# A gated cross-attention and FFN layer, rebuilt by tiles of 128 rows in strict order

## The chip, the cores and the metric

The kernel runs on all 8 cores of one Trainium2 chip. Each core computes one batch element; nothing is shared between them. The metric is the device time of the slowest core in microseconds (us). Engines are named as in the profile: PE (TensorE matmul), PEld (its weight loads), DVE (VectorE), ACT (ScalarE), POOL (GpSimd), SP (SyncE, which here only issues DMAs).

## The reference

```python
# x: (8, 256, 512), ctx: (8, 256, 512), all float32; one batch element a core
def attn(X, E):                       # 32 query heads of 16, 8 key/value groups
    q, k, v = X @ Wq.T + bq, E @ Wk.T + bk, E @ Wv.T + bv
    s = einsum(q, k) / 4              # 32 heads x 256 x 256
    s = where(mask, -inf, s); s = where(padding, -inf, s)
    return (softmax(s) @ v) @ Wo.T + bo
def ffn(h):                           # inner width 1536, weights rounded to fp8
    g = silu((h @ gate8) * gate_scale); u = (h @ up8) * up_scale
    return ((g * u) @ down8) * down_scale
x = x + tanh(g_xattn) * attn(layernorm(x), ctx)
x = x + tanh(g_ffn) * ffn(layernorm(x))
```

## The kernel before, in words

Every engine runs one list of named pieces, written out by hand: `PE_ORDER`, `ACT_ORDER`, `DVE_ORDER`, `POOL_ORDER` (lines 66 to 93). The lists are in program order; semaphores alone hold the engines together, and a piece that waits holds all that is behind it on its engine. SP's list is plain code (lines 280 to 308).

Numbers that need more than half precision are split in two float16 parts, `_h` (written by ACT, with the scale) and `_l` (the rest, written by DVE or POOL), and a product is three matmuls (`three`). The pieces:

- `stats1`, `ln1`, `power1`, `xT`, `xh`, `xl`: layernorm of x, transposed by PE, split. `ch`, `cl`: the context, split. `wk`, `wv`, `wq`, `wo`: the weights, split. DVE writes the low parts of Wk, Wv and the four chunks of Wq (L499 to L507), POOL those of Wo in two steps, a multiply (L322) and a subtraction (L325).
- `k`, `q`, `v`: the projections. `q` n is chunk n of 128 features for all 256 rows: 12 matmuls of 256 columns.
- `spread`: PE copies heads by matmuls with a 0/1 matrix (`sel`) so that a head's high and low parts lie in one strip of 64 partitions; 12 rounds of 4 matmuls through two banks (`oub`), each copied out by ACT (one by DVE).
- `maxima` n (L696, L548): for group g and row tile t, PE computes 4 heads' scores (128 rows by 256 keys), DVE adds the mask and takes the row maxima, 4 passes a piece, 64 in all. `mrow` (L704) transposes the maxima of two groups, `nm` (ACT, two passes) and `nm` (DVE) write minus the maximum as two float16 rows, and SP puts them into the strips of `qs` with four small DMAs (`put_rows`, L277), four times in all.
- `scores` n (L717, L721), 16 units: for group g and key tile kt, all 256 query rows. Two matmuls of 512 columns lay the mask into two PSUM banks (`scb`, in the second half of the stage `mxb` in turn with it), four of 256 columns add the scores. `exp` (ACT, L432) is one pass of 1024 elements. `weighted` n (L732) multiplies by v, four heads in four column groups of the array, in float32, four matmuls of 256 columns (two instructions each).
- For every two groups: `un` (ACT), `denT` (four transposes, L741), `atT` (DVE: reciprocal L566 and product L569), `attT` (two transposes, L747), `ath`, `atl` (split), `out` (six matmuls of 512 columns, L757, into `oub`).
- `x2`, `stats2`, `power2` (POOL), `ln2`, `x2T`, `h2h`, `h2l`, for row tile 0 and then 1: the residual, its layernorm, its transposes and split.
- `gu` n (L779), 12 pieces: gate and up for 128 features, 2 x 8 matmuls of 256 columns, into one of four banks. ACT scales `up` (L454) and takes the tanh (L455), DVE makes `ga` (L593), POOL multiplies (`fuse`, L357), ACT and DVE split (`fsplit` L459, `fl` L597).
- `down` (L790): 48 matmuls of 512 columns, 24 for each row tile. `y`: scale (L606) and add the residual (DVE L608 for one half of the columns, POOL `add_y` L361 for the other), then four stores.
- `cast`: the 12 slabs of the FFN weights, loaded by SP into six staging buffers, are rounded to fp8 by ACT (2), POOL (4, L348) and DVE (6, L601). From the seventh slab on a load waits until a buffer's cast is done.
- `warm`, `warm_av`, `warm_ou`: 54 matmuls of 512 columns on a tile of zeros whose result nobody reads, put where PE would otherwise be idle.

Of the kernel before, what the change touches and what calls it, by code (L numbers as in the profile page):

```python
# [13 lines left out]
UNITS = G * TT  # L26
CHUNKS = D // P
SLABS = 4
FS = FT // SLABS

# [10 lines left out]
RING = 4  # L41
# [7 lines left out]
SPREADS = [("k", 0), ("q", 0), ("q", 1), ("k", 1), ("q", 2), ("q", 3), ("k", 2), ("q", 4), ("q", 5), ("k", 3),  # L49
           ("q", 6), ("q", 7)]  # L50
BY_DVE = (0,)


def order(words):
# [9 lines left out]

PE_ORDER = order("""
    warm*12 xT warm*2 xT warm*4 k q spread q spread*2 q maxima spread q maxima spread v maxima spread warm_av maxima warm_av spread maxima
    mrow warm_av spread warm_av spread maxima warm_av spread warm_av maxima warm_av*2 spread*2 maxima warm_av*3
    scores maxima mrow scores warm_ou weighted maxima scores warm_ou weighted maxima scores warm_ou weighted
    maxima scores mrow warm_ou weighted maxima scores denT weighted
    maxima scores attT weighted maxima scores out weighted maxima scores weighted mrow scores weighted  # L70
    scores denT weighted scores attT weighted scores out weighted
    scores denT weighted scores attT weighted scores out weighted weighted denT warm*3 attT warm*3 out
    warm*8 x2T warm*5 x2T warm*6 gu*12 down*4
""")
ACT_ORDER = order("""
    masks ch*2 wk xh*2 wq*2 kh wq qh wq spread qh spread qh wv spread qh spread*2 mask_k spread nm spread*5
    gates exp nm wo exp wo exp cast exp*2 nm un exp*2 ath cast exp*2 nm un exp*2 ath exp*2 un exp*2 ath exp un ath
    h2h*2 gu*2 fsplit gu*2 fsplit*2 gu*2 fsplit*2 gu*2 fsplit*2 gu*2 fsplit*2 gu*2 fsplit*3
""")
DVE_ORDER = order("""  # L80
    stats1*2 ln1*2 cl wk columns xl*2 wq*2 kl wq ql spread wq ql*2 maxima wv ql maxima v maxima*3 nm maxima*5 nm maxima*3
    nm atT maxima atl maxima*2 nm atT atl gates atT atl atT atl x2 stats2 x2 ln2 stats2 ln2 h2l*2 ga*2 fl ga*2 fl*2
    cast*2 ga*2 fl*2 cast*2 ga*2 fl*2 cast*2 ga*2 fl*2 ga*2 fl*3 y*2
""")
POOL_ORDER = order("""
    power1*2 cl masks wo*2 cast*4 xb power2*2 fuse*12 add_y*2
""")
IN_MXB = tuple(range(10, UNITS, 2))
# [8 lines left out]
def three(w_h, w_l, d_h, d_l):  # L97

    return (w_h, d_h), (w_h, d_l), (w_l, d_h)
# [6 lines left out]


def place(j):

    at = L * (2 * (j % 2) + j // 2)  # L110
    return slice(at, at + L)


def xattn_ffn(nc, x, ctx_t, masks_in, cols_in, rows_in, Wq_t, Wk_t, Wv_t, Wo_t, gate_w, up_w, down_w, ident_in, sel_in,
# [5 lines left out]
    with es:  # L120
# [14 lines left out]

# [7 lines left out]
        sel = sb("sel", [P, 6, 2, P], f16)  # L143
# [6 lines left out]
        warm_ready = sem("warm_ready")  # L150
        masks_u8 = sb("masks_u8", [P, 2 * TT * L + L + 4], u8)
        padrow, padc = sb("padrow", [P, L], f32), sb("padc", [P, TT], f32)
# [9 lines left out]
        mx, junk = sb("mx", [P, TT, CHUNKS, 8], f32), sb("junk", [P, 2, HPG, L], bf16)  # L162
        nm, nm_h, nm_l = sb("nm", [8, CHUNKS, L], f32), sb("nm_h", [8, CHUNKS, L], f16), sb("nm_l", [8, CHUNKS, L], f16)
        ws = sb("ws", [P, 4, HPG, L], f32)
        un, rden = sb("un", [P, 2, 2, L], f32), sb("rden", [P, 2, 16], f32)
        att = sb("att", [P, 2, TT, P], f32)
# [4 lines left out]
        th, ga, up, ff = (ws[:, i, :, :] for i in range(4))  # L171
# [9 lines left out]
        def bank(name):  # L181
            return es.enter_context(nc.psum_tensor(name, [P, D], f32))

        mxb = es.enter_context(nc.psum_tensor("mxb", [P, 2 * D], f32))
        scb = es.enter_context(nc.psum_tensor("scb", [P, 2 * D], f32))
        avb, qpb, oub = bank("avb"), bank("qpb"), [bank("oub0"), bank("oub1")]
        q_banks = [qpb[:, 0:L], scb[:, 0:L], qpb[:, 0:L], scb[:, D:D + L]]
        gu_banks = [mxb[:, 0:D], mxb[:, D:2 * D], avb[:, :], qpb[:, :]]


        ld_x, ld_c, ld_wk, ld_wv, ld_wo = sem("ld_x"), sem("ld_c"), sem("ld_wk"), sem("ld_wv"), sem("ld_wo")
# [5 lines left out]
        scaled = sem("scaled")  # L197
        wq_high, wo_high, wo_low = sem("wq_high"), sem("wo_high"), sem("wo_low")
# [3 lines left out]
        consts_pool, columns_ready, tanh_g, gates_ready = (  # L202
            sem(n) for n in ("consts_pool", "columns_ready", "tanh_g", "gates_ready"))
        mask_step, masks_ready, xb_ready = sem("mask_step"), sem("masks_ready"), sem("xb_ready")
        padc_ready, mask_k_ready, ident_ready = sem("padc_ready"), sem("mask_k_ready"), sem("ident_ready")

        x2_done = sem("x2_done")
# [3 lines left out]
        xT_ready, x_high, x_low, c_high = (sem(n) for n in ("xT_ready", "x_high", "x_low", "c_high"))  # L211
        c_low = [sem("c_low0"), sem("c_low1")]
# [3 lines left out]
        spread_ready, spread_done = ([sem(f"{n}{i}") for i in range(2)] for n in ("spread_ready", "spread_done"))  # L216

        m_ready, m_free, mrow_ready = sem("m_ready"), sem("m_free"), sem("mrow_ready")
        nm_high, nm_low, rows_put = sem("nm_high"), sem("nm_low"), [sem(f"rows_put{m}") for m in range(CHUNKS)]
        t_ready, exp_done, w_ready, un_done = sem("t_ready"), sem("exp_done"), sem("w_ready"), sem("un_done")  # L220
        den_ready, recip_done, att_done = sem("den_ready"), sem("recip_done"), sem("att_done")
        attT_ready, at_high, at_low, out_ready = sem("attT_ready"), sem("at_high"), sem("at_low"), sem("out_ready")

# [3 lines left out]
        y_scaled, y_half, y_sum, stored = sem("y_scaled"), sem("y_half"), sem("y_sum"), sem("stored")  # L227

        masks_in = masks_in.bitcast(u8)
        Wq_v = Wq_t.rearrange("(k p) f -> p k f", p=P)  # L230
        slabs = []
        for c in range(SLABS):
            for w, w8 in ((gate_w, wg8), (up_w, wu8)):
                part = slice(c * FS * P, (c + 1) * FS * P)
                slabs.append((w.rearrange("(k p) f -> p k f", p=P)[:, :, part],
                              st_f[len(slabs)].rearrange("p (k f) -> p k f", k=KT), w8[:, :, part]))
        for c in range(SLABS):
            slabs.append((down_w[c * FS * P:(c + 1) * FS * P, :].rearrange("(c p) n -> p c n", p=P),
                          st_f[len(slabs)].rearrange("p (c n) -> p c n", c=FS), wd8[:, c * FS:(c + 1) * FS, :]))

        def mask_part(i, t):

            return masks_u8[:, (TT * i + t) * L:(TT * i + t + 1) * L]

        pad_bytes = masks_u8[:, 2 * TT * L:2 * TT * L + L]
        padc_bytes = masks_u8[:, 2 * TT * L + L:2 * TT * L + L + TT]

        def score_banks(n):

            return mxb if n in IN_MXB else scb  # L250

        def round_of(name, n):

            r = SPREADS.index((name, n))
            return r % 2, r // 2 + 1

        block = es.enter_context(nc.Block())


        @block.sync  # L260
        def _(sp):
# [583 lines left out]
```

## Time and profile before

| | us |
|---|---|
| three runs | 125.93, 125.71, 124.9 |
| median | 125.71 |
| span of the profiled execution, slowest core (core 0) | 122.7 |
| spans of the 8 cores | 120.5 to 122.7 |
| time of the profiled execution itself | not recorded; the median lies 3.0 above its span |

The span runs from the first to the last instruction of a core. The profile's busy time of PE counts each matmul from its start to a modelled end, so that matmuls in a row overlap: the step from one start to the next is the cost of one.

### The profile page before, as it was taken

To read this page: it belongs to the slowest core of one execution; us is meant where nothing else is said; L and a number is where in the kernel's file an instruction comes from. 1 tells how busy PE (TensorE), PEld (TensorE's weight loads), DVE (VectorE), ACT (ScalarE), POOL (GpSimd) and SP (SyncE) were. 2 spreads that over 40 slices of the span, in tenths; PEclk is the share of its full clock that TensorE was granted. 3 is DMA by queue.
4 is the path that set the end of the run, shared out by engine and by line. 5 is a ranking of instruction groups with operands and counts; after the bars stand their busy time and mean duration, and the time that the engine had idled before them with its cause. 6 is when DMAs were issued, how large, how long until landed. Compare 5 with 4: busy or idle time off the path is not lost.

```text
span 122.7 us, 2171 instructions; the slowest of 8 cores (120.5 to 122.7 us)
## 1 busy us (share of the span) xinstructions
PE 105.9 (86%) x786; PEld 56.9 (46%) x790; DVE 68.7 (56%) x225; ACT 58.8 (48%) x109; POOL 36.0 (29%) x40
## 2 busy tenths in 40 slices
PE   5906979997898896999899997878999999999960
PEld 2204567773443232333233333325688888854420
DVE  0045896598787485675324210396222999983072
ACT  2232844834736993865947572102165665572000
POOL 4003810000000499997003400011025254272031
PEclk9985599999999999999999999999999999999997
DMA  1999869990004904583924996000000000000004
GB/s 45 226 231 297 257 128 347 228 351 9 0 3 115 380 25 51 209 223 94 378 87 76 393 303 258 1 0 0 5 0 0 0 0 5 0 0 0 0 9 162
DMA packets 11753, 15.02 MB, mean 122 GB/s; under 512 B 544, under 2 KB 9184, under 8 KB 11744
## 3 DMA queue, kind: packets, MB, share of 16 engines
q1 hardware_dynamic: 11312, 14.58, 39.1%
q10 hardware_dynamic: 432, 0.31, 1.0%
q8 instruction: 6, 0.10, 0.3%
q14 instruction: 3, 0.02, 0.1%
HBM read 14.34 MB, written 0.52 MB: 121 GB/s over the span
## 4 chain that ended last, share of the span: by engine, by line
PE 60%; DVE 17%; DMA 10%; ACT 5%; issue 3%; SPq 2%; POOL 0%; DVEq 0%
PE mxb L779 9%; DMA cin<-in_ctx_t 8%; PE oub L790 7%; PE avb L732 6%; DVE junk L548 5%; PE avb L779 4%; PE qpb L779 4%; PE oub L757 4%; PE mxb L696 4%; PE scb L717 4%; PE oub L684 3%; PE scb L665 2%; PE qpb L665 2%; PE scb L721 2%; PE qpb L741 2%
## 5 line engine op out<-in xcount | busy, mean ns | idle before, releaser
L548 DVE CUSTOM_DVE_ANT_0 junk<-mxb,mask_q 128x256 bf16<-128x256 f32 x64 | 23.3, 420 | 8.0 <-PE mxb L696 8.0
L432 ACT ACTIVATE ws<-scb 128x1024 f32<-128x1024 f32 x13 | 13.2, 1019 | 7.2 <-PE scb L721 7.1
L626 PE MATMUL mxb<-warm_pe 128*128 128x512 bf16 x42 | 13.6, 469 | 1.4 <-POOL warm_pe L312 1.3
L357 POOL TENSOR_TENSOR ws<-ws 128x256 f32<-128x256 f32 x12 | 9.5, 803 | 17.1 <-DVE ws L593 17.1
L322 POOL TENSOR_SCALAR st_wo<-st_wo 128x1024 f32<-128x1024 f32 x2 | 5.5, 2773 | 25.7 <-ACT wo_h L373 25.7
L732 PE MATMUL avb<-ws,va 128*32 128x256 f32 x128 | 10.0, 390 | 0.5 <-DVE mx L548 0.3
L717 PE MATMUL scb<-mask_k,ident_b 128*128 128x512 bf16 x26 | 7.9, 384 | 1.7 <-DMA qs<-nm_l 0.9
L790 PE MATMUL oub<-wd,f_h 128*128 128x512 fp8e4 x24 | 9.1, 379 | 0.0
L790 PE MATMUL oub<-wd,f_l 128*128 128x512 fp8e4 x24 | 9.1, 379 | 0.0
L331 POOL TENSOR_TENSOR rs<-ve,mhalf 128x1 f32<-128x1 f32 x4 | 2.5, 614 | 21.9 <-DVE ve L469 21.9
L696 PE MATMUL mxb<-ks,qs 48*128 48x256 f16 x64 | 7.7, 275 | 1.2 <-DVE mx L548 1.2
L597 DVE TENSOR_TENSOR f_l<-ws,f_h 128x256 f16<-128x256 f32 x12 | 7.7, 652 | 1.0 <-ACT f_h L459 1.0
L626 PEld LDWEIGHTS mxb<-warm_pe 128*128 128x128 bf16 x43 | 4.9, 116 | 6.6 <-issue 3.0
L409 ACT ACTIVATE qs<-oub 128x512 f16<-128x512 f32 x8 | 4.7, 597 | 5.3 <-PE oub L684 5.2
L459 ACT ACTIVATE f_h<-ws 128x256 f16<-128x256 f32 x12 | 4.9, 416 | 4.6 <-POOL ws L357 4.6
L566 DVE RECIPROCAL rden<-qpb 128x16 f32<-128x16 f32 x4 | 1.0, 253 | 9.2 <-PE qpb L741 9.2
L637 PE MATMUL scb<-ident,xn 128*128 128x128 f32 x8 | 2.1, 424 | 4.4 <-DVE xn L474 4.4
L779 PE MATMUL mxb<-h_h,wg 128*128 128x256 f16 x24 | 5.6, 273 | 0.1
L465 DVE BATCH_NORM_STATS2 bst<-xin 128x6 f32<-128x512 f32 x2 | 1.4, 688 | 7.7 <-DMA xin<-in_x 7.7
L779 PE MATMUL mxb<-h_l,wg 128*128 128x256 f16 x24 | 5.6, 273 | 0.0
L779 PE MATMUL mxb<-h_l,wu 128*128 128x256 f16 x24 | 5.6, 273 | 0.0
L779 PE MATMUL mxb<-h_h,wu 128*128 128x256 f16 x24 | 5.6, 272 | 0.0
(170 smaller groups left out, 242.8 us busy)
## 6 DMA issues: line engine op xcount, KB each, us to landing
st_f<-in_gate_w SPq DMA_DIRECT2D x3, 768.0 KB, 6.8
st_f<-in_up_w SPq DMA_DIRECT2D x3, 768.0 KB, 8.2
st_f<-in_down_w SPq DMA_DIRECT2D x2, 768.0 KB, 7.6
st_wq<-in_Wq_t SPq DMA_DIRECT2D x4, 256.0 KB, 8.4
st_wo<-in_Wo_t SPq DMA_DIRECT2D x1, 1024.0 KB, 9.0
st_wq<-in_gate_w SPq DMA_DIRECT2D x1, 768.0 KB, 4.8
st_wo<-in_up_w SPq DMA_DIRECT2D x1, 768.0 KB, 4.8
st_wq<-in_down_w SPq DMA_DIRECT2D x1, 768.0 KB, 11.2
```

The costliest lines, as they stand in the source:

```text
L322: pool.tensor_scalar(stage, stage, scale, None, ALU.mult).then_inc(scaled, 1)
L357: pool.tensor_tensor(ff[:, n % RING, :], ga[:, n % RING, :], up[:, n % RING, :], ALU.mult).then_inc(ff_done, 1)
L432: act.activation(ws[:, n % 4, :, :], score_banks(n)[:, :].rearrange("p (j l) -> p j l", j=HPG), ACT.Exp, scale=1.0 / SSC).then_inc(exp_don ...
L548: last = dve.tensor_tensor_reduce(junk[:, n % 2, j, :], mxb[:, place(j)], mask_q[:, t, :], 1.0, -3.4e38, ALU.add, ALU.max, mx[:, t, g // 2 ...
L597: dve.tensor_tensor(f_l[:, n, :], ff[:, n % RING, :], f_h[:, n, :], ALU.subtract).then_inc(f_low, 1)
L626: mm(mxb[:, 0:D], warm_pe[:, 0:P], warm_pe[:, :], start=True, stop=True)
L665: last = mm(q_banks[n], w[:, n, k, :], d[:, k, :], start=k == 0 and s == 0, stop=k == KT - 1 and s == 2)
L696: last = mm(mxb[:, place(j)], qs[at:at + 3 * HD, pair, t * P:(t + 1) * P], ks[at:at + 3 * HD, g, :], start=True, stop=True)
L717: mm(score_banks(n)[:, D * half:D * (half + 1)].rearrange("p (k l) -> p k l", k=2), ident_b[:, :], mask_k[:, kt:kt + 1, :].broadcast_to([P ...
L732: last = mm(avb[32 * j:32 * (j + 1), L * (g % 2):L * (g % 2 + 1)], va[:, kt, g, :], ws[:, n % 4, 2 * (j % 2) + j // 2, :], start=kt == 0, ...
L779: last = mm(gu_banks[n % 4][:, L * i:L * (i + 1)], w[:, k, n * P:(n + 1) * P], d[:, k, :], start=k == 0 and s == 0, stop=k == KT - 1 and s ...
L790: last = mm(oub[t][:, :], d[:, c, t * P:(t + 1) * P], wd8[:, c, :], start=c == 0 and s == 0, stop=c == FT - 1 and s == 1)
```

## The change

The work is cut by row tiles of 128 throughout, so that tile 0 can go through attention, layernorm and FFN while tile 1 is in attention, and all five lists are new. SP's list is now written out too.

- Loads: x comes in two DMAs (one a tile), the context in two; the weights are laid out on the host so that a partition's part of a load is contiguous; Wk goes to ACT's queue, the masks to SP's.
- `q`: 8 pieces of 12 matmuls of 128 columns. Low parts of Wq chunks 1 to 3 and of Wv are written by POOL (`wql`, `wvl`), whose multiply has a second factor of 1.0. The mask sums are POOL's alone.
- Spread: one round for k (16 matmuls on strips of 32 rows, into four banks `quad`), copied by ACT and DVE; four rounds for q (8 matmuls each), one 1024-element copy each.
- Maxima: `mxh` (half a group of tile 0) and `mxg` (a group of tile 1). `mrow`, `nm` and the put are for one row tile: 8 instead of 4, one transpose, one ACT pass, two DMAs each, and one float16 row of minus the maximum instead of two.
- `sc` n, 16 units: group g of row tile t, both key tiles: the same two mask matmuls of 512 columns, then eight of 128. Units 1 and 3 use a second pair of banks. `wt`: eight matmuls of 128 columns (16 instructions). `un`, `denT`, `atT`, `attT`, `ath`, `atl` for four groups of one row tile; `out` for half of the heads of one row tile, six matmuls of 512 columns.
- `gu` n, 12 pieces: two tiles of 128 features for one row tile, 32 matmuls of 128 columns. ACT takes the tanh in two passes, DVE makes `ga` and then `ff` from PSUM in two passes; POOL and ACT's `up` pass are out of it.
- `down`: 24 matmuls of 512 columns for tile 0, 48 of 256 columns for tile 1, the left half of the output before the right one.
- POOL casts all 12 slabs. All fillers but 20 at the start are gone.

```diff
-RING = 4
+WS, FR = 3, 3
...
+SP_ORDER = order("""
+    x*2 c*2 wq sel wq masks wq wv wq wo slab*2 rows put slab put slab put slab put slab put slab put slab put slab put
+    slab*3 y*4
+""")
 PE_ORDER = order("""
-    warm*12 xT warm*2 xT warm*4 k q spread q spread*2 q maxima spread q maxima spread v maxima spread warm_av maxima warm_av spread maxima
...
-    warm*8 x2T warm*5 x2T warm*6 gu*12 down*4
+    warm*12 xT warm*3 xT warm*5 k q*2 spk spq q*2 mxh*3 q mxh q spq mrow q*2 mxh*3 spq mxh*3 mrow mxh*2 mrow spq v*2 sc*2 mxh*3 sc*2 wt
+    sc wt mxh wt*2 mrow mxg sc denT wt mxg wt attT mxg sc out sc wt mrow mxg wt mxg mrow denT sc attT mxg sc out
+    sc wt mxg mrow wt sc mxg wt x2T wt sc mrow gu sc wt denT gu sc wt attT gu sc wt out wt gu denT gu attT gu
+    down out down x2T gu*6 down*4
 """)
 ACT_ORDER = order("""
...
+    wk gates ch xh ch wq xh wq mask_k kh wq wv qh wq spk spq_lo wo qh wo qh spq nm qh spq nm*2 spq exp*5 un nm
+    exp ath exp*2 nm un nm exp ath exp*2 nm exp h2h un exp nm th exp fh th exp fh ath th exp fh un th*2 fh ath fh
+    th fh h2h th*2 fh th fh th fh th fh th fh*2
 """)
 DVE_ORDER = order("""
...
+    columns wk gates stats1*2 ln1*2 cl xl wq xl kl ql spk spq_hi mx*4 ql*2 mx*8 ql v mx*6 atT mx*2 atl mx*6 atT
+    mx atl mx x2 stats2 mx*2 ln2 mx*2 h2l ga ff atT fl ga ff fl atl ga ff fl atT ga ff ga ff fl atl fl ga ff fl
+    x2 stats2 ln2 y*2 h2l ga ff ga ff fl ga ff fl ga ff fl ga ff fl ga ff fl*2 y*2
 """)
 POOL_ORDER = order("""
-    power1*2 cl masks wo*2 cast*4 xb power2*2 fuse*12 add_y*2
+    power1*2 cl mask_q wql*3 wvl wo*2 xb cast*8 power2 cast*4 power2 ya*2
 """)
-CAST_BY = {"ACT": (0, 1), "Pool": (2, 3, 4, 5), "DVE": (6, 7, 8, 9, 10, 11)}
-DOWN = [(0, range(0, 9)), (1, range(0, 9)), (0, range(9, FT)), (1, range(9, FT))]
+CAST_BY = {"Pool": tuple(range(12)), "DVE": (), "ACT": ()}
+DOWN = [(0, range(0, 6), 0), (0, range(6, FT), 0), (1, range(0, 6), 0), (1, range(6, FT), 0), (1, range(0, 6), 1),
+        (1, range(6, FT), 1)]
...
+        gu_banks = [quad[:, b, :] for b in (2, 3, 2, 3, 2, 3, 0, 1, 2, 3, 0, 1)]
+        SECOND = (1, 3)
...
-                pool.tensor_scalar(stage, stage, scale, None, ALU.mult).then_inc(scaled, 1)
+                pool.tensor_scalar(stage, stage, scale, 1.0, ALU.mult, ALU.mult).then_inc(scaled, 1)
...
+                    for kt in range(TT):
+                        for i in range(2):
+                            for b in range(2):
+                                at = 2 * P * kt + P * i
+                                last = mm(quad[:, banks.start + b, at:at + P],
+                                          ks[64 * b:64 * b + 3 * HD + 1, g, tile(kt)],
+                                          qs[64 * b:64 * b + 3 * HD + 1, 2 * g + i, tile(t)],
+                                          start=False, stop=kt == 1 and i == 1)
...
+                    for kt in range(TT):
+                        for j in range(HPG):
+                            last = mm(avb[32 * j:32 * (j + 1), tile(g % 4)], va[:, kt, g, :],
+                                      ws[:, n % WS, j % 2, kt, j // 2, :], start=kt == 0, stop=kt == TT - 1)
...
+                    for i, w in enumerate((wg8, wu8)):
+                        for e in range(2):
+                            f, at = 2 * u + e, 2 * P * i + P * e
+                            for k in range(KT):
+                                for s, d in enumerate((h2_h, h2_l)):
+                                    last = mm(gu_banks[n][:, at:at + P], w[:, k, tile(f)], d[:, k, tile(t)],
+                                              start=k == 0 and s == 0, stop=k == KT - 1 and s == 1)
```

## Rows read from the trace of the kernel before

**Rows 1.** The page: the span, and the clock line of its 40 slices.

```profile
span 122.7 us, 2171 instructions; the slowest of 8 cores (120.5 to 122.7 us)
...
PEclk9985599999999999999999999999999999999997
```

**Rows 2.** Windows: length, busy PE, PEld, DVE, ACT, POOL, clock, DMA share, GB/s.

```profile
25.00:39.00 14.00, 12.69 (x105) 7.02 (x107) 12.06 (x63) 6.85 (x15) 0.00 (x0) 1.00 0.22 75
...
37.80:74.20 36.40, 34.08 (x291) 11.04 (x294) 17.83 (x87) 24.61 (x32) 18.18 (x10) 1.00 0.64 203
79.70:87.10 7.40, 6.01 (x30) 2.74 (x28) 5.77 (x12) 1.20 (x2) 1.12 (x2) 1.00 0.00 0
87.10:108.30 21.20, 21.16 (x193) 18.90 (x194) 14.09 (x25) 11.26 (x30) 7.59 (x10) 1.00 0.01 2
```

**Rows 3.** The chain that ended last, attention (start, us, what).

```profile
38.19 0.43 PE scb L717 x2
...
68.00 0.54 PE scb L717 x2
68.54 0.33 PE scb L721 x4
68.86 0.59 PE qpb L741 x4
69.45 0.57 PE avb L732 x8
...
70.88 0.37 PE qpb L747 x2
```

**Rows 4.** The same chain, between attention and gate/up.

```profile
79.69 0.76 DVE x L578
80.47 0.71 DVE bst L465
81.20 0.19 DVE mv L467
...
83.88 0.56 POOL rs L331
84.47 0.56 DVE xn L474
...
85.76 0.61 ACT h_h L448
86.39 0.70 DVE h_l L587
```

**Rows 5.** The same chain, down and the last add.

```profile
108.27 9.08 PE oub L790 x42
...
119.58 0.72 DVE yt L608
```

**Rows 6.** Timeline of PE, first and last of v's 24 matmuls.

```profile
26.00 0.22 PE L655 MATMUL avb<-wv_h,ch 128*128 128x128 f16 x1
...
27.29 0.22 PE L655 MATMUL avb<-wv_l,ch 128*128 128x128 f16 x1
```

**Rows 7.** Groups of instructions, by form (busy us, mean ns, idle before).

```profile
L548 DVE CUSTOM_DVE_ANT_0 junk<-mxb,mask_q 128x256 bf16<-128x256 f32 x64 | 23.3, 420 | 8.0 <-PE mxb L696 8.0
...
L432 ACT ACTIVATE ws<-scb 128x1024 f32<-128x1024 f32 x13 | 13.2, 1019 | 7.2 <-PE scb L721 7.1
...
L597 DVE TENSOR_TENSOR f_l<-ws,f_h 128x256 f16<-128x256 f32 x12 | 7.7, 652 | 1.0 <-ACT f_h L459 1.0
...
L322 POOL TENSOR_SCALAR st_wo<-st_wo 128x1024 f32<-128x1024 f32 x2 | 5.5, 2773 | 25.7 <-ACT wo_h L373 25.7
...
L325 POOL TENSOR_TENSOR wo_l<-st_wo,wo_h 128x1024 f16<-128x1024 f32 x2 | 4.3, 2136 | 0.2
...
L348 POOL CAST wu<-st_wo 128x1536 fp8e4<-128x1536 f32 x1 | 1.5, 1467 | 0.4 <-DMA st_wo<-in_up_w 0.4
```

**Rows 8.** Timeline of POOL, its half of cl.

```profile
12.68 1.16 POOL L344 TENSOR_TENSOR cl<-cin,ch 128x512 f16<-128x512 f32 x1 [2.04 <-ACT ch L378]
```

More of the change, by code:

```diff
@@ new lines, in _ @@
+                        pe.wait_ge(q_low, CHUNKS)
+                    for k in range(KT):
+                        for s, (w, d) in enumerate(three(wv_h, wv_l, ch, cl)):
+                            last = mm(avb[:, KV * n:KV * (n + 1)], d[:, k, tile(n)], w[:, k, :],
+                                      start=k == 0 and s == 0, stop=k == KT - 1 and s == 2)
+                    last.then_inc(v_ready, 1)
+                if name == "spk":
+                    pe.wait_ge(ld_sel, 16)
+                    pe.wait_ge(k_low, 1)
+                    pe.wait_ge(x_low, TT)
+                    for e in range(2):
+                        for part, half in enumerate((kh, kl)):
+                            for r in range(4):
+                                strip = slice(32 * r, 32 * r + 32)
+                                last = mm(quad[:, r, L * e:L * (e + 1)], sel[strip, e, part, :], half[strip, :],
+                                          start=part == 0, stop=part == 1)
+                    last.then_inc(spread_ready, 1)
@@ new lines, in _ @@
+                if name == "spq":
+                    pe.wait_ge(q_low, n + 1)
+                    pe.wait_ge(spread_done, 2 * (n + 1))
+                    for part, half in enumerate((qh, ql)):
+                        for r in range(4):
+                            strip = slice(32 * r, 32 * r + 32)
+                            last = mm(quad[:, r, 0:L], sel[strip, 2, part, :], half[strip, n, :],
+                                      start=part == 0, stop=part == 1)
+                    last.then_inc(spread_ready, 1)
@@ new lines, in _ @@
+                if name == "mxh":
+                    g, b = divmod(n, 2)
+                    if n % 4 == 0:
+                        pe.wait_ge(spread_done, 2 * (g // 2 + 2))
+                    past(pe, m_free, n - 1)
+                    for i in range(2):
+                        last = mm(mxb[:, b, L * i:L * (i + 1)], qs[64 * b:64 * b + 3 * HD, 2 * g + i, 0:P],
+                                  ks[64 * b:64 * b + 3 * HD, g, :], start=True, stop=True)
+                    last.then_inc(m_ready, 1)
@@ L789, in _ @@
                         for s, d in enumerate((f_h, f_l)):
-                            last = mm(oub[t][:, :], d[:, c, t * P:(t + 1) * P], wd8[:, c, :], start=c == 0 and s == 0,
+                            last = mm(bank, d[:, c, tile(t)], wd8[:, c, part], start=c == 0 and s == 0,
                                       stop=c == FT - 1 and s == 1)
-                    if n >= TT:
+                    if tiles[-1] == FT - 1:
                         last.then_inc(down_ready, 1)
@@ L821 @@
     mask = np.asarray(inputs["mask_SxS2_bc0"])
-    tiles = [np.reshape(m, (TT, P, L)).transpose(1, 0, 2).reshape(P, TT * L) for m in (mask, mask.T)]
+    tiles = [tiled(m).reshape(P, TT * L) for m in (mask, mask.T)]
     pad = np.asarray(inputs["mask_BxS2_bk0"])
```

636 lines of the change are left out of this document (293 added, 343 removed).

## The prediction

> **What bounds the kernel now.** I read the page first: span 122.7 us on the slowest core, and a granted TensorE clock at full speed but for two dips, one early and one in the tail [rows 1]. Then the windows, to see what PE's busy time is made of. From 25 to 39 us PE shows 12.69 us of 14, yet much of that is filler: `warm` matmuls on zeros that hold the clock while DVE works through the row maxima (64 passes, about 0.34 us from one to the next) [rows 2, 7]. From 37.8 to 74.2 us (attention proper) PE is busy 34.08 of 36.40, from 87.1 to 108.3 (gate and up) 21.16 of 21.20; there it is the bound. From 79.7 to 87.1 us PE's 6.01 us are again almost all filler: the tiles' x2, statistics, transposes and h2 splits run one behind another on DVE, POOL and ACT, and nothing of attention or FFN can run [rows 2, 4]. The chain of waits says the same: from 38.19 us on it is PE in attention, DVE/POOL/ACT between 79.7 and 87.1, PE in gate/up and down, then a short tail [rows 3 to 5]. So the time is PE's real work, plus the maxima stage ahead of 38 us, plus 7.4 us between the halves, plus the tail. The span is one profiled execution's; its own time is not shown. The runs' median, 125.71, is 3.0 us above the span, and I add these 3.0 us to what I get for the span. A change under about 1% (1.3 us) can't be told from none here.
>
> **Part by part: up to the first scores.** The loads arrive in longer rows and x in two halves, but the start still runs through both halves of the context, their split, and POOL's `cl`, which began at 12.68 us [rows 8]; I give it nothing. Splitting Wq's chunks 1 to 3 moves from DVE to POOL. POOL's one low part of 1024 elements is 2.77 + 2.14 us [rows 7], so 2.46 us for a chunk of 512. Ahead of the first stand `cl` 1.16 [rows 8], the mask (768 elements at POOL's 2.7 ns an element, 2.1, and some 2.2 for two sums and the cast of ident): 12.7 + 1.16 + 4.3 + 2.46 = 20.6 us. Then q's chunk 1 (24 matmuls, 1.35) and the first maxima at some 22.3. The multiply now has two operators; no row has that form. Bounds: the cast's 0.95 ns an element [rows 7] and 2.7; I take 2.7, the same operation's row, and keep 1.5 us for the other end. Three new orders matter from there: the spread of q for chunk m needs `ql` m, `ql` 3 stands behind maxima half-pass 11 on DVE, and the first scores need the last spread to be copied out of their bank. 12 half-passes of 0.69 = 8.3; two `ql` 1.0; hand-offs and copies of 1.0 us (a 1024-element ACT pass is 1.02 [rows 7]) leave DVE idle for some 2; `ql` 3, spread and copy 1.8: 22.3 + 8.3 + 1.0 + 2 + 1.8 = 35.4. v is queued behind that spread on PE (24 x 0.056 = 1.35, partly under the copy): first scores at **36.2 us**, 2 us sooner than 38.19 [rows 3]. The other half of the maxima (tile 1's) goes under attention, as many of them do now.
>
> **From the first scores to the end, PE's own work.** All fillers but the first 20 go. What stays: scores, 16 units: two mask matmuls 0.54, then eight of 128 columns where now four of 256 take 0.33 [rows 3]. The 128-column weight loads and matmuls of v stand 0.056 us apart (26.00 to 27.29, 24 of them) [rows 6], so eight cost between 0.33 (by columns) and 0.45; with 0.39 it is 0.93 x 16 = 14.9. Weighted sums, 16 units: eight f32 matmul instructions of 256 columns in four column groups take 0.57 [rows 3]; now sixteen of 128. By columns 0.57, by v's spacing 16 x 0.056 = 0.90, by the price of one instruction of today's (0.071) 1.14. I take 0.70, since the columns are the same and the groups overlap: 11.2. Maxima left over 3.3, five `mrow` 1.0, denT 4 x 0.59, attT 4 x 0.37 [rows 3], out 24 matmuls of 512 at 0.216 (9.08 us for 42 [rows 5]) 5.2, x2T 1.0. Gate and up: 384 matmuls of 128 columns where now 192 of 256 take 21.2 [rows 2]: 384 x 0.056 = 21.5. Down: 24 x 0.216 for tile 0, and 48 of 256 columns at 0.11 for tile 1: 10.5. Sum 14.9 + 11.2 + 3.3 + 1.0 + 3.9 + 5.2 + 1.0 + 21.5 + 10.5 = **72.5**, so PE alone would be done at 108.7.
>
> The Trainium skill speaks against these narrow matmuls: TensorE: Matmul & The Clock Gate, section Back-to-back issue gap, gives about 81 ns a matmul for N=128 in a stream of weight loads and matmuls. By it gate and up would be 31.1 us, 9.6 more; the trace disagrees, with 56 ns for just such pairs [rows 6].
>
> **What PE waits for.** Tile 1's attention is queued so that tile 0's FFN runs between its units, and the other way round. I followed the four queues, unit by unit. (a) 36 to 68 us: PE waits for the exp of the next unit (1.02 us, and only units 1 and 3 have second banks), for the row put of tile 0's last groups and for that of tile 1's first (`nm`, then two DMA issues of SP where there were four), for `atl` ahead of `out`. Most of it lies beside other pieces; I count 3.0 us, against 2.3 us idle in the same stage now, with its fillers [rows 2]. (b) Tile 0's x2, statistics, power, ln2, h2 are hidden under units 8 to 12: the gain. Tile 1's come behind `out` 3, with only the second half of tile 0's down (2.6 us) ahead: 0.76 + 0.71 + 0.19 + 0.1 + 0.56 + 0.56 + transposes 0.6 + 0.61 + 0.70 with hand-offs is 5.1 [rows 3, 4]; 5.1 - 2.6 - 0.5 (PE's own) = 2.0 exposed. (c) Tile 1's down needs the last f: tanh, ga, two ff (now DVE's, not POOL's), the split and f_l, of 0.4 to 0.65 each [rows 7], 2.9 us, covered by 2.2 of down: 0.7. 108.7 + 5.7 = 114.4. POOL's casts, all 12 now on it at 1.47 [rows 7], must not delay tile 0: POOL's list from 12.7 is `cl` and mask 5.5, Wq and Wv lows 9.8, Wo 9.8, xb 5.3, eight casts 11.8, which ends at 55 us, and its next job, tile 0's power, is wanted at about 63. That is 8 us of cover. SP: a slab behind a put waits for `nm`; slab 7 behind put 5 (about 57 us) lands near 61, its cast ends at 62.5, just in time.
>
> The tail: half a tile's scale and add (0.41 + 0.72), and 120.3 to 122.7 as now for the store [rows 1, 5], 3.7 with hand-offs. Span 114.4 + 3.7 = 118.1; time **121.1**.
>
> **Rivals.** *Small matmuls cost by the instruction* (slower). Place: weighted sums and scores. If an f32 matmul in a column group keeps today's 0.071 us at half the columns, each unit costs 0.44 more, 7.0 in all, with nothing to hide it since PE is the bound: 128.1; with the scores (8 x 0.082) also, 132.4. It decides from 0.35 us a unit above my price. For it: 8 in 0.57 is more than columns alone need elsewhere; against: v at 0.056 and overlapping groups. The skill's 81 ns would have this effect in gate and up, 130.7, and its share of the chance is small, 0.02, by rows 6. Together 0.13. *POOL or the slabs are late* (slower or no gain): POOL's two-operator multiply dearer, or slabs 6 to 8 held on SP behind the puts, so that tile 0's power comes after 63. Price: what it is late past 8 us; 4 to 7 us would give 125 to 128. For it: puts and slabs stand in turn on one queue; against: the sum above. 0.12. *The clock falls.* Between 23 and 35 us PE has a 0.17 us piece each 0.69 us and no filler. In the page's slices the clock is at half from 9 to 15 us, after the first fillers had run out, and lower again in the tail [rows 1]. A spell over the start of the scores would cost some 3 us: 124.1, about no change to 1% faster. 0.10. *POOL's multiply is cheap and the hand-offs overlap*: 1.5 less ahead of the scores, weighted at 0.57 (2.1 less): 117.5. 0.15.
>
> **How the numbers follow.** The forecast 121.1 has 0.50, its own range 118.5 to 124.4; cheap 0.15, clock 0.10, POOL late 0.12, small matmuls 0.13. Faster by over 1% (below 124.45): 0.50 + 0.15 + half the clock's = 0.70. Within 1%: the other 0.05 and 0.05 of POOL's = 0.10. Slower: 0.13 + 0.07 = 0.20. The range 115.5 to 129 leaves out the dear end of the small matmuls and little below.
>
> **What would show it.** First scores at 36 us; gate/up units of 1.8 us; a weighted unit near 0.70; tile 0's gate/up starting near 68 and interleaved with attention; one gap of about 2 us ahead of tile 1's gate/up; no PE idle of 7 us; the last down near 114. It is wrong if PE's idle between 36 and 92 us is far over 3 us, if a weighted unit is over 1 us, or if the clock is at half after 25 us.

## The result and the profile after

The changed kernel takes 136.98 us (median of 4 executions, 136.84 to 137.45) against 125.53 for the kernel before on the same occasion (4, 124.9 to 125.93): ratio 1.0924, 95% interval 1.0855 to 1.0994. The forecast was 121.1, range 115.5 to 129: wrong in size and in sign. The kernel before has 58 fillers by its `PE_ORDER`, not the 54 given above.

Ahead of everything else stands the page of the profiled execution, its span and its clock line:

```profile
span 135.6 us, 2982 instructions; the slowest of 8 cores (131.0 to 135.6 us)
...
PEclk9995598555555588888888888888888888888888
```

Against [rows 1], the clock is at half in slices 8 to 14 (some 24 to 47 us), and then never at full again: the 8 is a granted 0.81. Neither is in the trace of before. The windows of the slowest core (length; busy PE, PEld, DVE, ACT, POOL; clock; DMA share; GB/s), to be held against [rows 2]:

```profile
25.00:39.00 14.00, 10.86 (x86) 6.32 (x85) 6.92 (x34) 4.59 (x7) 13.59 (x12) 0.50 0.23 57
...
60.00:75.00 15.00, 13.44 (x130) 5.76 (x133) 8.69 (x42) 5.97 (x10) 2.93 (x2) 0.81 0.47 141
75.00:90.00 15.00, 14.72 (x224) 9.86 (x213) 7.88 (x30) 8.14 (x15) 3.60 (x4) 0.81 0.46 135
90.00:105.00 15.00, 15.00 (x190) 11.57 (x188) 8.92 (x20) 5.99 (x17) 4.24 (x3) 0.81 0.25 84
```

PE is as busy as the forecast wanted, on a slower clock. The chain that ended last says where this core stands at each step (start, us, what):

```profile
1.63 7.05 DMA cols<-in_cols
...
17.13 1.32 PE avb L619 x12
...
45.69 0.85 PE quad L698 x2
...
51.30 0.37 PE quad L705 x8
51.67 0.67 PE avb L719 x16
...
81.54 2.10 PE quad L770 x32
...
113.25 12.79 PE quad L770 x192
...
128.17 4.44 PE mxb L784 x32
```

First scores at 45.69, not 36.2. A score unit's eight narrow matmuls take 0.37 us, a weighted unit 0.67 and a unit of gate/up 2.10, all at a clock of 0.81. Two faults are visible at once: the start is late, and everything after it runs slow.

The same kernel was timed on four more occasions, on four chips. On one of them (e5, below) no core had a mean clock under 0.86; there it took 126.83 us against 125.82, ratio 1.001 (0.9961 to 1.006). So the 1.09 is a mixture: a kernel about as fast as before, plus a clock level that it drew in most executions on three of five occasions. Ratios compare only the undisturbed executions of two sets, so that in a mixed set the ratio is of those without 0.81, while medians and counts are of all.

### The profile page after: what moved, and what is told of

Read it like the earlier page. It is cut to its first block, busy times and chain, and to the rows that moved or that the text cites. A ratio compares the mean times of both kernels' runs of the same rounds, so it can differ in the third digit from the quotient of the medians.

```text
span 135.6 us, 2982 instructions; the slowest of 8 cores (131.0 to 135.6 us)
## 1 busy us (share of the span) xinstructions
PE 114.7 (85%) x1208; PEld 72.9 (54%) x1208; DVE 66.4 (49%) x233; ACT 51.3 (38%) x98; POOL 43.6 (32%) x47
## 4 chain that ended last, share of the span: by engine, by line
PE 67%; DVE 13%; DMA 10%; ACT 4%; issue 2%; POOL 1%; SPq 1%; ACTq 1%; DVEq 0%
PE quad L770 19%; PE mxb L784 8%; DVE junk L518 6%; PE quad L698 5%; PE avb L719 5%; DMA cols<-in_cols 5%; DMA st_f<-in_up_w 5%; PE avb L632 4%; PE mxb L670 3%; PE quad L705 3%; PE mxb L744 2%; PE mxb L606 2%; PE tpb L632 2%; PE avb L641 2%; PE mxb L678 2%
## 5 line engine op out<-in xcount | busy, mean ns | idle before, releaser
L415 ACT ACTIVATE ws<-quad 128x1024 f32<-128x1024 f32 x16 | 16.4, 1025 | 16.6 <-PE quad L705 15.3
L770 PE MATMUL quad<-h_h,wg 128*128 128x128 f16 x96 | 13.9, 239 | 1.4 <-DVE h_l L555 1.4
L770 PE MATMUL quad<-h_l,wg 128*128 128x128 f16 x96 | 13.9, 239 | 0.0
L770 PE MATMUL quad<-h_h,wu 128*128 128x128 f16 x96 | 13.9, 239 | 0.0
L770 PE MATMUL quad<-h_l,wu 128*128 128x128 f16 x96 | 13.9, 239 | 0.0
L698 PE MATMUL quad<-mask_k,ident_b 128*128 128x512 bf16 x32 | 11.6, 449 | 0.3 <-ACT ws L415 0.3
L784 PE MATMUL mxb<-wd,f_h 128*128 128x256 fp8e4 (+1 forms) x36 | 11.7, 349 | 0.0
L784 PE MATMUL mxb<-wd,f_l 128*128 128x256 fp8e4 (+1 forms) x36 | 11.7, 349 | 0.0
L719 PE MATMUL avb<-ws,va 128*32 128x128 f32 x256 | 11.6, 309 | 0.0
L770 PEld LDWEIGHTS quad<-h_l,wg 128*128 128x128 fp8e4 x96 | 10.4, 108 | 0.1
```

Source lines behind the costliest of these rows:

```text
L415: act.activation(ws[:, n % WS, :, :, :, :].rearrange("p b k j q -> p b (k j q)"), quad[:, score_banks(n), :], ACT.Exp, scale=1.0 / SSC).th ...
L698: mm(quad[:, banks.start + b, :].rearrange("p (k j q) -> p k j q", k=2, j=2), ident_b[:, :], mask_k[:, :, tile(t)].rearrange("p k (o q) -> ...
L719: last = mm(avb[32 * j:32 * (j + 1), tile(g % 4)], va[:, kt, g, :], ws[:, n % WS, j % 2, kt, j // 2, :], start=kt == 0, stop=kt == TT - 1)
L770: last = mm(gu_banks[n][:, at:at + P], w[:, k, tile(f)], d[:, k, tile(t)], start=k == 0 and s == 0, stop=k == KT - 1 and s == 1)
L784: last = mm(bank, d[:, c, tile(t)], wd8[:, c, part], start=c == 0 and s == 0, stop=c == FT - 1 and s == 1)
```

## The experiments

**First: fillers, width, and the old fillers taken out.** e1 puts 48 matmuls on zeros (7, 12 and 29; its expectation says 44) where PE waits in the maxima stage.

```
-    ... k q*2 spk spq q*2 mxh*3 q mxh q spq mrow q*2 mxh*3 spq mxh*3 mrow mxh*2 mrow spq v*2 sc*2 ...
+    ... k q*2 spk warm*7 spq q*2 mxh*3 q mxh q fillq*12 spq mrow q*2 mxh*2 fillt*4 mxh spq fillt*3 mxh fillt*4
+    mxh mxh mrow fillt*4 mxh fillt*4 mxh fillt*10 mrow spq v*2 sc*2 ...
```

> The changed kernel with 44 filler matmuls of zeros put back where PE is idle between 20 and 36 us (7 of 512 columns, the rest of 256). In the changed kernel's profile the granted clock is 0.50 from 23 to 47 us and 0.81 from there to the end. Theory A (the half clock comes from PE's idle places in the maxima stage, and the 0.81 follows from falling and coming back): no 0.50 spell after 20 us, the clock near 1.0 to the end, first scores at 37 to 39 us instead of 45.5, span 118 to 122. Theory B (the 0.81 is set off by something else, such as dense streams of narrow matmuls, and the fillers change only the half-clock spell): first scores at 38 to 40 us, but 0.81 from 21 us to the end, span 127 to 130. Rival C (the half clock has nothing to do with the idle places): the spell stays, span about 135.

123.84 us (123.31 to 135.1, 5 executions), ratio 0.9822 (0.9763 to 0.9882). The half-clock stretch between 20 and 47 us is gone; this core's page and chain:

```profile
PEclk9985559999999999999999999999999995999999
```

```profile
41.73 0.43 PE quad L704 x2
...
48.01 0.57 PE avb L725 x16
...
76.67 1.79 PE quad L776 x32
...
100.57 12.47 PE quad L776 x192
```

At full clock a weighted unit is 0.57 and a gate/up unit 1.79, 56 ns a matmul. One execution in five still had cores at 0.81. First scores are 4 us sooner on this core than in the profile of the changed kernel, and still 5.5 late against 36.2.

e2 gives q's matmuls 256 columns (48 in place of 96), waiting for both halves of x:

```
-                    pe.wait_ge(x_low, t + 1)
-                    for k in range(KT):
+                    pe.wait_ge(x_low, TT)
+                    for k in range(2 * t, 2 * t + 2):
...
-                            last = mm(q_banks[m][:, tile(t)], w[:, m, k, :], d[:, k, tile(t)],
+                            last = mm(q_banks[m], w[:, m, k, :], d[:, k, :],
```

> The changed kernel, with q's 96 matmuls of 128 columns made 48 of 256 (both row tiles at once, half of the contraction in each piece); nothing else is changed. The granted clock first leaves full speed at about 21 us, right after 24 of these matmuls. Theory B1 (narrow matmuls, each with its own weight load, set off the 0.81): no 0.81 at 21 us, perhaps later in the gate/up stage. Theory A (idle places): the half-clock spell from 23 us stays and so does the 0.81 behind it, span 133 to 136, as before the edit.

130.48 us (125.93 to 137.37, 6): 0.76 to 0.79 on some cores in two of six, half-clock stretches as before. Width of q alone cures neither. (A fifth execution, 131.28, has a core with a mean clock of 0.867 that ended after 129.5 us; the counts below leave it out.)

e3 is the kernel before with gate/up in 384 matmuls of 128 columns:

```
-                        for k in range(KT):
-                            for s, d in enumerate((h2_h, h2_l)):
-                                last = mm(gu_banks[n % 4][:, L * i:L * (i + 1)], w[:, k, n * P:(n + 1) * P], d[:, k, :],
+                        for t in range(TT):
+                            for k in range(KT):
+                                for s, d in enumerate((h2_h, h2_l)):
+                                    at = L * i + P * t
+                                    last = mm(gu_banks[n % 4][:, at:at + P], w[:, k, n * P:(n + 1) * P],
+                                              d[:, k, t * P:(t + 1) * P],
```

> The kernel before, with gate and up's 192 matmuls of 256 columns made 384 of 128 (same columns, twice the weight loads); nothing else is changed. If narrow matmuls cost by the column, as v's row says, and the clock stays: gate/up stage 21.5 us instead of 21.2, ratio 1.00 to 1.005. By the 81 ns of the skill: 31 us, ratio 1.08. If theory B1 holds (narrow streams set off the 0.81), the clock falls from 1.00 to 0.81 some us into the stage: 21.5/0.81 = 26.5 and down 11.2, together 7 us more, ratio 1.055.

126.29 us, ratio 1.0039 (0.9997 to 1.008), no 0.81. The first rival (small matmuls cost by the instruction) falls for gate/up, and narrow dense matmuls there do not bring the slow clock. The Trainium skill (TensorE: Matmul & The Clock Gate, section Back-to-back issue gap) has about 81 ns for N=128. The runs disagree, as [rows 6] had: e3's gate/up takes 21.6 us on the slowest core (87.59 to 109.21), 56 ns a matmul.

e4 is the kernel before without its `warm_av` fillers in the maxima stage (the word taken out of PE_ORDER, nothing else). They are eleven; the expectation's 9 are those that core 0's trace has a record of.

> The kernel before without the 9 fillers of the maxima stage (25 to 38 us); its other 45 fillers stay. Theory A: PE's idle places drop the clock to 0.50 for one spell or more from about 30 us on, and the clock after it is 0.81; span 128 to 140, ratio 1.04 to 1.12. If only the half clock comes and full speed returns: 3 us more, ratio 1.02 to 1.03. If the spreads and maxima left are enough to hold the clock: ratio 1.00.

130.44 us (129.0 to 132.51), ratio 1.0324 (1.0238 to 1.0411). Its clock line against [rows 1]:

```profile
PEclk9995599999975798569999999999999999999999
```

Fillers of that stage are worth 3% in the kernel before: the clock falls to half, with breaks, once they are gone, as it does in the changed kernel. No core was at 0.81.

**Second: the changed kernel again, and the versions of it.** e5 is the changed kernel unchanged.

> The changed kernel as it is, beside the others of this group on one chip, as their control. Theory A (idle places of PE set off the half clock, and with it the 0.81): ratio 1.07 to 1.10 as before, at least one die at 0.76 to 0.80 mean clock in most executions. If the 0.81 belongs to one chip and not to the kernel: cores near 0.93 throughout and a ratio near 1.03.

126.83 us (125.15 to 128.28, 11), ratio 1.001 (0.9961 to 1.006), mean clock of the cores 0.86 to 0.94 and no 0.81 in any. Its slowest core's page and, of the core shown before (span 121.6), the chain:

```profile
span 123.3 us, 2982 instructions; the slowest of 8 cores (121.0 to 123.3 us)
...
PEclk9997569955996579999999999999999999999999
```

```profile
17.32 1.32 PE avb L619 x12
...
42.33 0.85 PE quad L698 x2
...
92.50 2.59 PE mxb L784 x12
...
96.42 0.76 DVE x L546
...
101.65 10.91 PE quad L770 x192
...
114.69 3.82 PE mxb L784 x32
```

From the first scores to the end of gate/up it is 112.56 - 42.33 = 70.2 us here and 126.04 - 45.69 = 80.4 at 0.81. Of the 14.0 us between the two spans of this core, 10.1 lie there, 3.4 ahead of the scores and 0.5 behind: the 10.1 are the price of the level on this core. e6 has only the first of e1's fillers (`warm*7` behind `spk`).

> The changed kernel with only the 7 fillers of 512 columns at 20.3 us, where PE waits for the copy of the spread of k; the 37 later ones are left out. In the changed kernel all cores went from 1.00 to 0.81 at about 21 us, in that wait. If that first wait alone sets off the 0.81, it is gone here, and only half-clock spells of the maxima stage stay: mean clock near 0.93, ratio 1.02 to 1.04. If the whole stage matters: as the changed kernel, ratio 1.07 to 1.10.

124.93 us (123.23 to 136.73, 10), ratio 0.9924 (0.9868 to 0.9979); three of ten executions at 0.81, seven at 123.2 to 125.0. e7 is e1 with POOL's work for tile 0's statistics put ahead of two casts:

```
-    ... cast*8 power2 cast*4 ...
+    ... cast*6 power2 cast*6 ...
```

> The changed kernel with all 44 fillers, and POOL's power for tile 0's layernorm moved ahead of the casts of slabs 6 and 7. In the profile with fillers POOL does it at 69.44 us, behind cast 7, which waits for slab 7; tile 0's statistics are done by about 67. My step (SP and POOL are just in time, nothing exposed): 0 to 1 us less than with the fillers alone, ratio 0.975 to 0.985. Rival POOL-late: 2 to 3 us less, ratio 0.96.

124.07 us (123.83 to 135.24, 4); the three without 0.81 took 123.8 to 124.1, as e1's did. So POOL's order costs nothing here: on core 3 its work for tile 0 comes at 68.52 in place of 69.44, and x2's transposes start at 70.83, in e1 at 70.73. No run moves the slabs themselves. In the profile of after the chain does pass through a slab's landing (69.50, 6.73 us) and its cast, but PE is busy 14.72 of the 15 us from 75 on, so that it can have cost little there. e8 is e1 with the start reordered:

```
 DVE
-    columns wk gates stats1*2 ln1*2 cl xl wq xl kl ql spk spq_hi mx*4
+    stats1*2 ln1*2 cl wk columns xl wq xl kl ql spk spq_hi gates mx*4
 ACT
-    wk gates ch xh ch wq xh wq mask_k kh wq wv qh wq spk spq_lo wo qh
+    ch*2 wk xh wq xh wq kh wq wv qh wq spk spq_lo mask_k gates wo qh
 POOL
-    power1*2 cl mask_q wql*3 wvl
+    power1*2 cl wql mask_q wql*2 wvl
```

> The changed kernel with all 44 fillers, and the start reordered: DVE takes the statistics and layernorm of x ahead of the columns (which land at 9.5 us, x at 5), ACT splits both halves of the context ahead of Wk and takes the gates later, POOL the first Wq low part ahead of the mask. The first k matmul is at 18.5 us now; theory (the order behind the cols load is what made the start 4 to 5 us later than forecast): k at 12 to 15, first scores 3 to 5 us sooner, ratio 0.94 to 0.96. Rival (the loads themselves, Wk, masks and Wq, come too late for any order): first scores no more than 1 us sooner, ratio 0.975 to 0.985.

130.43 us (120.94 to 131.66, 6). Cores with a mean clock of 0.98 or more now end after 114.0 to 117.7 us, sooner than any core of the changed kernel (119.3 at the least) or of the kernel before (120.1) in these runs; but five of six executions had cores at 0.81, which took 126 to 130.

**Third: what brings 0.81 on.**

> The changed kernel unchanged, on a third occasion, to see how often the granted clock of 0.81 comes up: on the first occasion it held in some cores of all four executions (median 136.98 us), on the second in none of eleven (126.83 us). Theory A, that the 0.81 level belongs to the chip and the occasion: mean clocks are either all near 0.86 to 0.94 (median 125 to 128 us) or near 0.76 to 0.80 in most executions (133 to 137 us). Theory B, that it belongs to the kernel with a chance per execution: a mixture, some executions near 126 us and some near 134 us.

137.64 us (134.22 to 138.31, 8): cores at 0.76 to 0.79 in all eight, ratio 1.0973 (1.0914 to 1.1032), on another chip than e5's. e10 is the kernel before with q's matmuls split to 128 columns (the loop over `t` put around q's loops as e3 does for gate/up).

> The kernel before with q's matmuls split into twice as many of 128 columns, the same products and sums; everything else as before. Theory N, that narrow matmuls of the early stage, at a weight load for every 50 ns or so, are what makes the chip grant 0.81: some executions at 133 to 137 us, mean clock 0.76 to 0.85. Theory D, that it isn't the width: no mean clock below 0.93, time 125 to 127.5 us, ratio 0.995 to 1.01.

125.59 us (124.9 to 126.3, 12), ratio 0.9994 (0.9962 to 1.0027), never 0.81. e11 is e8 with e2's edit; e12 is the changed kernel with e8's start and no filler.

> The version with all fillers and the reordered start (130.43 us median, five of six executions with at least one die at 0.81 to 0.83 of the clock), with q's matmuls as 48 of 256 columns in place of 96 of 128. Theory N: the 0.81 level becomes rare, median near 121 us. Theory D: it stays in most executions, median 129 to 131.5 us; q can then start only when both row tiles of x are split, which costs under 1 us.

> The changed kernel with the reordered start of the engines' orders and no filler added. Theory F, that the added fillers push the load up and bring the 0.81 level on: it is rarer here than the five of six of the version with fillers and start; time of executions without it some 121 to 124 us (first scores 4 us earlier than in the changed kernel, half-clock spells as in it). Theory S, that the earlier, denser projections bring it on, fillers or not: 0.81 in most executions, 130 to 134 us.

e11: 120.76 us (119.82 to 122.15, 6), ratio 0.9607 (0.9546 to 0.9668). e12: 122.46 us (121.19 to 124.58, 6), ratio 0.9679 (0.9602 to 0.9756). Neither had a core at 0.81, on the chip on which the changed kernel had it in all eight. Of e11, the page and the chain of the core shown before (span 116.6):

```profile
span 120.4 us, 2981 instructions; the slowest of 8 cores (114.3 to 120.4 us)
...
PEclk9996799959999999999999999999999995999998
```

```profile
14.36 1.48 PE tpb L638 x12
...
36.24 0.43 PE quad L704 x2
...
95.07 12.53 PE quad L776 x192
...
109.75 3.82 PE mxb L790 x32
```

First scores at 36.24. In e12, without fillers, they are at 39.05:

```profile
12.89 1.32 PE avb L619 x12
...
39.05 0.85 PE quad L698 x2
```

So on this core k comes at 12.9 in place of 17.3, the first scores gain 3.3 us by the start alone (42.33 to 39.05) and 2.8 more by the fillers that keep the clock up (with q at 256 columns beside them). The median over the eight cores of each profile is 42.1 in e5, 37.6 in e12 and 36.5 in e11: 4.5 and 1.1.

In e11 the clock is not held to the end: the page has a 5 in slice 34. Behind the 2 us in which PE waits for tile 1's layernorm it falls to half in five of the eight cores, the slowest among them, and there the 192 matmuls of tile 1's gate/up take 12.5 us, in the other three 10.91. In e16 it is seven cores of eight, in e1 two, in e5 one, in e12 none. The 1.6 us come with the last gap that the change leaves; no run fills it, so that this is how the two stand in the traces and not a cause shown.

**Fourth and fifth: side by side.** The four versions on one chip, then q's width against the changed kernel on another.

> The changed kernel unchanged, as the marker of this occasion: either near 137 us with dies at 0.76 to 0.79 in nearly every execution, or near 126.5 us with none. If the 0.81 level comes with the late start of k (17 us, all cores at once after an idle stretch), it is here in most executions and not in e15; if only with the chip, e13 to e16 go together.

> The version with all fillers, reordered start and q at 128 columns (e8 again). If q's width is what decides beside the fillers: 0.81 on some die in most executions (128 to 131 us), and not in e16. If the chip decides: as e16, whichever way.

> Reordered start alone (e12 again): without the 0.81 level 121 to 125 us. If fillers decide, none here where e14 has it; if the earlier start cures it whatever the chip, none here where e13 has it.

> Fillers, reordered start, q at 256 columns (e11 again): 120 to 121.5 us, ratio 0.955 to 0.97, if it is free of the 0.81 level as a kernel and not by the occasion; 128 to 131 us in some executions otherwise.

> The changed kernel with q's matmuls as 48 of 256 columns and nothing else (e2 again). If q's halves bring the 0.81 level on: clearly fewer executions with it than in e18, median below 131 us, most executions at 126 to 129 us. If the late start of k is enough: as e18.

> The changed kernel as the marker: about 137 us with 0.76 to 0.79 on some cores in nearly every execution, as on three of four occasions, or about 126.5 us with none, in which case e17 tells nothing of it.

All counts, by chip: executions in which some core had a mean clock under 0.85, of all executions, with the median of all. e16's ratio is 0.9614 (0.9569 to 0.9658). The versions of the kernel before (e3, e4, e10) had none in 27. e17's 131.17, at 0.851, is left out as e2's 131.28 is.

| version | first occasion | chip A (e1 to e4) | chip B (e5 to e8) | chip C (e9 to e12) | chip D (e13 to e16) | chip E (e17, e18) |
|---|---|---|---|---|---|---|
| before | | 0 of 13 | 0 of 19 | 0 of 17 | 0 of 9 | 0 of 11 |
| changed kernel | 4 of 4, 136.98 | | 0 of 11, 126.83 | 8 of 8, 137.64 | 7 of 7, 137.15 | 1 of 6, 128.54 |
| q at 256 columns | | 2 of 6, 130.48 | | | | 5 of 8, 135.17 |
| all fillers | | 1 of 5, 123.84 | | | | |
| first filler (e6) | | | 3 of 10, 124.93 | | | |
| all fillers, POOL's order (e7) | | | 1 of 4, 124.07 | | | |
| fillers and start | | | 5 of 6, 130.43 | | 3 of 5, 130.22 | |
| start alone | | | | 0 of 6, 122.46 | 1 of 5, 123.12 | |
| fillers, start, q at 256 | | | | 0 of 6, 120.76 | 0 of 5, 121.6 | |

What follows: (1) Which chip it runs on decides much, but the kernel decides too: on chips C and D the changed kernel had 0.81 in 15 of 15, the start alone in 1 of 11, e11's version in none of 11, and the kernel before in none of 26. (2) q's width by itself is not the cause: 5 of 8 with 256 columns against 1 of 6 with 128 on chip E, and none of 12 with 128 in the kernel before. (3) With fillers and the early start, q at 128 columns had it in 8 of 11, at 256 in none of 11; side by side only on chip D, 3 of 5 against none of 5, which is too few to call it shown. (4) On chip B the fillers go with it: none of 11 in the changed kernel, 9 of 20 in e6, e7 and e8, which all have fillers (e7 and e8 with other edits beside them). They are not needed for it, as chips C and D show, so they are a rival for chip B that no run settles.

The level comes to pairs of neighbouring cores, as in e13 (span and mean clock of six of its cores):

```profile
core 2: 120.3 us, clock 0.929
core 3: 119.3 us, clock 0.942
core 4: 134.1 us, clock 0.765
core 5: 133.1 us, clock 0.785
core 6: 119.7 us, clock 0.942
core 7: 120.7 us, clock 0.928
```

## Why the prediction was wrong, point by point

**The step that failed: that PE's own work is priced at full clock from the first scores to the end.** The rival "the clock falls" had 0.10 of the chance, one spell at half, and a price of 3 us. What came was another level: 0.81 from some 21 us on, held to the last matmul. It cost 10.1 us between the first scores and the end of gate/up, 14.0 in the span of one core, the half clock and all (e5 beside the profile of after, on two chips). It is nearly the whole of the slowdown: where it was absent the ratio was 1.001 on chip B, and on chip E five executions took 127.08 to 129.21 beside 126.08 of the kernel before.

**Why even then not 121.1.** On e5's core the span is 121.6 and the slowest core's 123.3, where 118.1 was forecast. One term hid part of this. The 3.0 us from span to time were taken from a profiled execution that was a quick one: in all 69 executions of the kernel before that were timed beside the experiments the time is 1.7 to 1.8 us above the slowest core's span. By steps:

- *Start, "I give it nothing": wrong, 4.6 us.* DVE's new order begins with `columns`, and these land only at 8.68, 7.05 us after their issue; `wk`, the gates' constants, statistics, `xn` and with them x's transposes stand behind them. DVE's first pieces in the profile of after, and its first in e12:

```profile
8.71 0.17 DVE L473 TENSOR_SCALAR bq_c<-cols 128x4 f32<-128x4 f32 x1 [8.71 <-DMA cols<-in_cols]
...
9.67 0.68 DVE L450 BATCH_NORM_STATS2 bst<-xin 128x6 f32<-128x512 f32 x1
```

```profile
4.11 0.69 DVE L450 BATCH_NORM_STATS2 bst<-xin 128x6 f32<-128x512 f32 x1 [4.11 <-DMA xin<-in_x]
```

  k is at 17.13, in the kernel before at 12.50 on the same core. A queue's order, read against the landing times of what its first pieces need, would have shown this. e12 and e11 put it back; they reorder ACT and POOL too, and the share of each list was not measured.
- *Clock in the maxima stage: the rival's place and price were right.* A half-clock stretch does come, at 24 to 47 us in the profile of after, and in slices 9 to 15 of e5's page, with a break. e4 finds it worth 3.2% in the kernel before, e1 some 1.9% in the changed one with a late start (0.9822 beside e5's 1.001, on two chips). The forecast took out the fillers and left the clock at full; the trace of before had shown full clock only with them.
- *POOL's low part, 2.46: too dear.* The two-operator multiply of 1024 elements takes 1.04 us, of 512 0.62, where [rows 7] have 2.77 for 1024 with one; a chunk is 0.62 + 1.15 = 1.77. What the cheaper chunks gained does not show behind the late start. These are POOL's groups of after:

```profile
L299 POOL TENSOR_TENSOR wq_l<-st_wq,wq_h 128x512 f16<-128x512 f32 x3 | 3.5, 1153 | 0.2
...
L296 POOL TENSOR_SCALAR st_wo<-st_wo 128x1024 f32<-128x1024 f32 x2 | 2.1, 1042 | 0.0
L296 POOL TENSOR_SCALAR st_wq<-st_wq 128x512 f32<-128x512 f32 x3 | 1.9, 617 | 0.3
```

- *Weighted unit 0.70: 0.57 measured,* the price by columns, 16 x 0.13 = 2.1 us less. *Gate/up 21.5: right,* 12 units of 1.79 = 21.5. Scores' eight: 0.33 (0.39 taken).
- *Waits 3.0 and 2.0: right.* In e5 PE idles 0.87 us between 44 and 46, 0.42 us in 48 to 60, 1.47 in 60 to 75, none in 75 to 90, and 2.02 in 90 to 105, which is the gap ahead of tile 1's gate/up. That the clock can fall to half behind this gap (1.6 us, e11) had no term:

```profile
48.00:60.00 12.00, 11.58 (x181) 5.72 (x171) 6.11 (x31) 6.32 (x9) 1.47 (x1) 1.00 0.21 69
60.00:75.00 15.00, 13.53 (x185) 7.22 (x186) 11.09 (x49) 7.89 (x13) 3.44 (x3) 1.00 0.47 159
75.00:90.00 15.00, 15.00 (x248) 11.69 (x246) 7.02 (x19) 7.66 (x17) 5.86 (x4) 1.00 0.42 160
90.00:105.00 15.00, 12.98 (x137) 8.89 (x135) 8.23 (x22) 3.78 (x11) 1.95 (x3) 1.00 0.05 19
```

So the interleaving does what it was to do: the 7.4 us between the halves shrank to 2.0. From the first scores to the end of gate/up the forecast comes to 72.5 - 5.3 (tile 1's down) + 5.0 (waits) = 72.2; e5 has 70.2. The weighted units' 2.1 and the scores' 1.0 are less than forecast; the smaller pieces together took about 1 more. With the start put in order and the clock held up to the gap, e11 and e16 measure 120.76 and 121.6, and e11's first scores stand at 36.24 on core 3 (35.4 to 38.9 on the eight). That this is the forecast's number is in part luck: it is reached by a kernel with two faults mended that the forecast had not seen, and the slowest cores of e11's executions end after 117.9 to 120.4 us, in the median 119.0 and not 118.1, which the 3.0 us from span to time make up for.

**What stays open.** What brings 0.81 on. Shown is that it depends on the chip and on the kernel, that the reordered start makes it rare on two chips on which the changed kernel always had it, and that neither narrow matmuls nor missing fillers are enough. In the traces it begins in one place alone: 4.1 to 5.3 us after k's first matmul, in each of the 18 cores of five profiles that have it (after, e8, e9, e13, e17). PE has then run k, q's first chunk and k's spread without a break, all but the first matmuls at full clock. In 16 of the 18 (all but e8's two) the clock falls while PE stands idle for some 1.95 us, until the copy of k's spread is done. In after, core 3 (PE, clock, DMA share, GB/s), with the matmul that ends the wait:

```profile
20.50:21.00 0.50, 0.00 (x0) 1.00 1.01 328
21.00:21.25 0.25, 0.00 (x0) 0.91 0.91 295
21.25:21.50 0.25, 0.00 (x0) 0.81 0.83 311
```

```profile
22.27 0.31 PE L661 MATMUL quad<-qh,sel 32*128 32x256 f16 x4 [1.94 <-DVE ks L506]
```

The idle place itself is not needed: e8's two cores fall while PE runs the fillers that were put there, and e6 with those seven fillers alone had the level in 3 of 10. Nor is it enough: e5 and e12 have the same wait at full clock. Why this start mostly escapes it with k at 12.9 and q following at once, as in e12, no run tells; nor why chip B, where the changed kernel never had it, had it in five of six of e8 and in four of the fourteen of e6 and e7.

## What to carry to other kernels

Price a PE-bound plan at the clock that its own pattern will get: where an edit takes out fillers or packs PE's early work, ask for the clock line of several executions on several chips before believing a ratio. Read the head of each engine's order against the landing time of what its first piece needs; a small load that landed at 8.7 us and stood first in DVE's order kept DVE from the statistics of x until 9.67, where e12 begins them at 4.11, and k came 4.6 us late. A version is better only when all its parts hold: interleaving the tiles gave nothing (1.001) as it stood, 3% (0.9679) with the start put right, and 4% (0.9607 and 0.9614, with q at 256 columns) with the fillers too. A gap of 2 us that a plan leaves in dense work may cost more than its own length: here it was followed by a half-clock stretch, 1.6 us, on some cores.

## What the runs showed of the hardware

- A granted clock of 0.81 for the rest of the run, in pairs of neighbouring cores (0 and 1, 2 and 3, 4 and 5, 6 and 7): in all 67 cases in these runs in which one core of a pair had a mean clock under 0.83, the other was under 0.86, while the pair beside it on the die was untouched (0.86 or more) in 37. The Trainium skill (TensorE: Matmul & The Clock Gate, Part 1, section Seeing it yourself) has a peak-current limiter that takes a die to 13/16 once three of its cores run dense matmuls. The traces have the level; they differ in that it comes by pairs, and in none of 69 executions of the kernel before, though its PE is dense from 87 to 108 us [rows 2].
- It begins between 21.1 and 22.4 us in the changed kernel and e17, at 16.5 and 16.7 in e8, both cores of a pair within 0.3 us of each other by their own starts, mostly while PE stood idle, and in no profile later in the span, though gate/up is as dense.
- At 0.81 a gate/up unit takes 2.10 in place of 1.79, a factor of 1.17, less than 1 / 0.81 = 1.23.
- Sixteen f32 matmuls of 128 columns in four column groups take 0.57 us at full clock, as eight of 256 did [rows 3].
- After an idle place of 2 us between two dense stretches the clock stayed at full in some cores and fell to half in others of the same execution: in e11 five of eight, where 192 matmuls took 12.5 us in place of 10.91.
